# A selective scan's once-a-group work: stores behind loads in SyncE's order, two PSUM copies on another engine, running sums one pair later

### What does this kernel compute?

```python
dbc = jnp.einsum('bkcl,krc->bkrl', xs, x_proj_w)
dlt, b, c = (dbc[:, :, :R], dbc[:, :, R:R + N], dbc[:, :, R + N:])
dlt = jax.nn.softplus(jnp.einsum('bkrl,kdr->bkdl', dlt, dt_proj_w) + dt_proj_b[None, :, :, None])
dA = dlt[..., None] * A_log[None, :, :, None, :]
phi = jnp.exp(-jnp.cumsum(dA, axis=3))
dbx = dlt[..., None] * jnp.swapaxes(b, 2, 3)[:, :, None] * xs[..., None]
h = phi * jnp.cumsum(dbx / (phi + 1e-12), axis=3)
y = jnp.einsum('bkdln,bknl->bkdl', h, c) + Ds[None, :, :, None]
```

### What does the change do?

SyncE's stores of a group's parts come one step later, and behind that step's load of exponents. The two copies out of PSUM (`copy_dbc`, `copy_bc`) run on ScalarE at the end of its step in place of VectorE; the zero fill of a short group's padding becomes an activation with scale 0. The running sums follow pairs 4, 5 and 6 of the step in place of 3, 4 and 5.

```diff
             for s_ in range(FROM, UNTIL):
-                if (g := due(s_, PART_LEAD - 1)) is not None:
-                    store_parts(g)
                 if real(s_ + 4):
                     load_z(s_ + 4)
+                if (g := due(s_, PART_LEAD - 2)) is not None:
+                    store_parts(g)
...
+            def copy_dbc(g):
+                act.wait_ge(dbc_mm, g + 1)
+                if g:
+                    act.wait_ge(dt_mm, TILES * g)
+                    act.wait_ge(bc_mm, g)
+                if width[g] < held[g]:
+                    link(act, pads, nc.scalar.activation(dbc[:, width[g]:held[g]], s.ident[0:DBC, 0:held[g] - width[g]],
+                                                         ACT.Copy, scale=0.0))
+                src = ps_z[0:DBC, at["dbc", g, 0] % 2, 0:width[g]]
+                nc.scalar.activation(dbc[:, 0:width[g]], src[:, ::-1] if g // GPK % 2 else src, ACT.Copy
+                                     ).then_inc(dbc_copied, 1)
+
+            def copy_bc(g):
...
+                if g >= 2:
+                    act.wait_ge(w_done, 8 * first[g - 1])
+                nc.scalar.activation(bc[0:ROWS, g % 2, 0:n, :],
+                                     ps_z[0:ROWS, at["bc", g, 0] % 2, 0:n * 64].rearrange("p (c m) -> p c m", m=64),
+                                     ACT.Copy).then_inc(bc_copied, 1)
...
                     copy_y((s_ - 2) // 2)
+                if (g := due(s_, DBC_LEAD)) is not None:
+                    copy_dbc(g)
+                if (g := due(s_, BC_LEAD)) is not None:
+                    copy_bc(g)
                 if (g := due(s_, DT_LEAD)) is not None:
                     softplus(g)
...
-            def copy_dbc(g):
-                dve.wait_ge(dbc_mm, g + 1)
...
-            def copy_bc(g):
...
-                    if g is not None and p in (3, 4, 5):
-                        running_sum(g, p - 3)
+                    if g is not None and p in (4, 5, 6):
+                        running_sum(g, p - 4)
                     if g is not None and p == 7:
                         keep_sums(g)
-                if (g := due(s_, DBC_LEAD)) is not None:
-                    copy_dbc(g)
-                if (g := due(s_, BC_LEAD)) is not None:
-                    copy_bc(g)
```

More of the change, by code:

```diff
@@ L570, in gain @@
                                      scale=-1.0).then_inc(g_done, 1)
+            def copy_dbc(g):
[10 more added lines that the diff above has]
+            def copy_bc(g):
+                n = held[g] // ROWS
+                act.wait_ge(bc_mm, g + 1)
+                act.wait_ge(set_up, 2)
+                if g >= 2:
[3 more added lines that the diff above has]
+                                     ACT.Copy).then_inc(bc_copied, 1)
             def copy_y(ci):
```

### Where does the old version spend its time?

One profiled execution on the slowest core, in us unless ns is written; L12 is line 12 of the kernel. 1 busy time (PEld: TensorE's weight loads), 2 busy tenths in 40 slices (PEclk: granted clock), 3 DMA queues, 4 the chain that ended last, 5 costly groups with the idle time before them and its releaser, 6 DMA issues. The chain is left out here.

```text
span 2634.1 us, 31667 instructions
## 1 busy us (share of the span) xinstructions
PE 2166.7 (82%) x8970; PEld 1328.2 (50%) x8970; DVE 2111.6 (80%) x5372; ACT 1795.3 (68%) x2381; POOL 1589.4 (60%) x1387
## 2 busy tenths in 40 slices
PE   6588888988888888888888888888888884689996
PEld 3244444545445545444454444444554442479982
DVE  7389899889988988998898998998994598543336
ACT  2288788777877877787787877888892643423336
POOL 3557777677777767768777776777775274000001
PEclk9689899899999989899898998999999987789996
DMA  2321221122122112212211212212111100102011
GB/s 63 133 57 26 48 48 42 27 54 53 21 54 49 32 35 56 51 21 55 48 34 40 55 28 45 54 29 43 39 24 50 27 0 0 36 0 52 23 43 31
DMA packets 229023, 107.01 MB, mean 41 GB/s; under 512 B 193379, under 2 KB 224923, under 8 KB 227416
## 3 DMA queue, kind: packets, MB, share of 16 engines
q1 hardware_dynamic: 228576, 104.36, 18.2%
q0 software_dynamic: 112, 0.53, 0.1%
q10 hardware_dynamic: 168, 0.12, 0.0%
HBM read 74.74 MB, written 30.21 MB: 40 GB/s over the span
## 5 line engine op out<-in xcount | busy, mean ns | idle before, releaser
L481 PE MATMUL n_ps_s<-s_u,s_tri 123*123 123x384 f32 (+1 forms) x2432 | 1098.6, 539 | 154.7 <-DVE s_u L747 153.2
L747 DVE SCALAR_TENSOR_TENSOR s_u<-s_phi,n_bc,n_ps_s 123x192 f32<-123x192 f32 x2432 | 885.0, 404 | 106.7 <-PE n_ps_s L481 106.0
L737 DVE SCALAR_TENSOR_TENSOR s_u<-s_u,n_bc,n_ps_x 122x192 f32<-122x192 f32 x2432 | 885.8, 404 | 16.5 <-issue 11.2
L645 POOL TENSOR_TENSOR n_half<-s_u 122x384 f32<-122x384 f32 x608 | 631.3, 1046 | 411.0 <-DVE s_u L747 405.3
L552 ACT ACTIVATE s_phi<-n_ps_z 123x512 f32<-123x512 f32 x912 | 527.7, 595 | 320.8 <-PE n_ps_z L451 317.5
L481 PEld LDWEIGHTS n_ps_s<-s_u,s_tri 123*123 123x123 f32 (+1 forms) x2432 | 386.6, 198 | 394.6 <-issue 201.8
L564 ACT ACTIVATE s_u<-s_phi,s_eps 122x1024 f32<-122x1024 f32 x456 | 522.4, 1146 | 0.0
L451 PEld LDWEIGHTS n_ps_z<-n_ad,n_z 96*123 96x123 bf16 x1824 | 255.3, 151 | 445.5 <-issue 261.6
L451 PE MATMUL n_ps_z<-n_ad,n_z 96*123 96x256 bf16 x1824 | 374.6, 301 | 124.8 <-issue 87.9
L569 ACT ACTIVATE s_u<-s_u 122x1024 f32<-122x1024 f32 x456 | 465.6, 1058 | 0.0
L649 POOL TENSOR_TENSOR n_half<-n_half 122x384 f32<-122x384 f32 x304 | 318.8, 1049 | 11.9
(11 more groups left out here) (210 smaller groups left out, 2396.2 us busy)
## 6 DMA issues: line engine op xcount, KB each, us to landing
n_z<-zc_scratch SPq DMA_DIRECT2D x912, 45.8 KB, 2.8
zc_scratch<-n_parts SPq DMA_DIRECT2D x48, 366.0 KB, 3.1
n_xg<-xi_scratch SPq DMA_DIRECT2D x15, 732.0 KB, 5.1
s_tw<-in_tw SPq DMA_DIRECT2D x8, 648.0 KB, 4.7
xi_scratch<-s_phi SPq DMA_DIRECT2D x3, 1152.0 KB, 4.2
xi_scratch<-s_u SPq DMA_DIRECT2D x3, 1152.0 KB, 8.2
p_ti<-in_ti SPq DMA_DIRECT2D x8, 432.0 KB, 3.9
zc_scratch<-n_parts SPq DMA_DIRECT2D x12, 274.5 KB, 2.7
```

The costliest lines, as they stand in the source:

```text
L481: nc.tensor.matmul(ps_s[0:ROWS + 1, i % 3, 0:2 * E], s.tri[0:n, :], xs[0:n, j % B, p * 2 * E:(p + 1) * 2 * E], start=True, stop=True).then ...
L645: p_.tensor_tensor(half[:, i, :], x[:, 0:2 * E], x[:, 2 * E:4 * E], ALU.add).then_inc(halved, 1)
L737: ins = v_.scalar_tensor_tensor(by_gd(xs[0:ROWS, j % B, n * E:(n + 1) * E]), by_state(gs[0:ROWS, j % 2, :], n), scalar(j, ROWS, 0, n), by_ ...
L747: ins = v_.scalar_tensor_tensor(by_gd(xs[0:ROWS + 1, j % B, n * E:(n + 1) * E]), by_state(phi[0:ROWS + 1, j % PR, :], n), scalar(j, ROWS + ...
```

### How fast was the old version?

| | before |
|---|---|
| time, median of 3 (lowest to highest) | 2634.81 us (2634.2 to 2639.14) |
| profiled execution: its time, its span | 2636.78 us, 2634.1 us |
| VectorE busy | 2111.6 us, 80% |
| TensorE busy | 2166.7 us, 82% |
| ScalarE busy | 1795.3 us, 68% |
| GpSimd busy | 1589.4 us, 60% |
| granted TensorE clock, mean | 0.909 |
| running sums (L778), busy; idle before them | 71.3 us; 28.4 us, ended by GpSimd's product (L618) |

### What happened to the run time?

New time over old: 0.9564, so faster.

The changed kernel takes 2521.1 us (2518.88 to 2522.54), against 2634.95 us for the kernel before in the same runs: 113.9 us less, a ratio of 0.9564 with a 95% interval of 0.9547 to 0.9581. It is faster, and 6 us above the predicted 2515 us.

The account below looks back on a forecast made before the run. VectorE was taken to set the scan's pace. Stall 75 to 90 us, copies 38 and sums perhaps 5 gave 118 to 133 us, less 5 to 10 taken back by TensorE and ScalarE: 2515 us, range 2475 to 2565.

Parts of the forecast that it names:

- The main cause: In the scan, exponent loads held behind SyncE's stores: nearly the whole stall goes, 19 groups at 4 to 5 us, 75 to 90 us.
- 5 to 10 us that TensorE and ScalarE would take back: Taken off the summed gain, since these two engines are nearly as loaded as VectorE: some 5 to 10 us.
- the load which is held now has time in hand: At SyncE's moved stores: the next exponent load still has two steps before it is used.
- The copies: PSUM copies moved to ScalarE: of 3.3 us a group on VectorE some 2 stay gained, 19 x 2 = 38 us.
- half of the 2.3 us of waiting: After two pairs of states VectorE meets it again, since triangles stand behind the same matmuls in TensorE's order.
- The running sums: Later sums on VectorE remove at most the 12 us or so they wait for GpSimd's product, perhaps 5 us.
- the stall: VectorE standing still in the scan while TensorE's exponents wait for a held load; 75 to 90 us expected to go.
- The strongest way to a slower kernel: ScalarE copies late behind exponent passes, triangles held 2 us at 38 copies (76 us), stall moves: 2700 us; slower 0.03.

### Why was the prediction right?

**The main cause.** The kernel became 113.9 us faster mainly because SyncE no longer held one exponent load behind the wait for a group's last split part. With the stores moved alone the kernel took 2543.38 us against 2635.26 us: 91.9 us of the 113.9. Before, that load was sent at 1007.0 us, when GpSimd was done; TensorE's exponents began 4.4 us late, and VectorE, which sets the pace, stood still for 3.78 us, then 0.32 us more and 0.79 us at the next step:

```profile
1016.31 0.74 DVE L747 SCALAR_TENSOR_TENSOR s_u<-s_phi,n_bc,n_ps_s 123x192 f32<-123x192 f32 x2 [0.32 <-PE n_ps_s L481]
...
1024.34 0.74 DVE L737 SCALAR_TENSOR_TENSOR s_u<-s_u,n_bc,n_ps_x 122x192 f32<-122x192 f32 x2 [0.79 <-issue]
```

That is 4.9 us in the group shown. Over the whole kernel, with the stores moved alone, VectorE's waits ahead of the weighing fell from 106.7 to 28.2 us and ahead of the driving from 16.5 to 6.1 us: 88.9 us. The prediction counted 19 groups at 4 to 5 us and put this term at 75 to 90 us: right in mechanism, and 2 us low at its upper end. It also took off 5 to 10 us that TensorE and ScalarE would take back; nothing of that shows, since 88.9 us of waits gave 91.9 us of time.

SyncE took its list in order here, so that a store which wasn't ready held the load behind it. The Trainium skill says where such a wait sits (DMA: Bandwidth & Descriptors, Anatomy of one DMA): the DMA engines wait on no semaphore; the sequencer that issues does, before it sends anything. The trace agrees: the last exponents out of the load's buffer had ended at 981.2 us, and the load left at 1007.0 us, 0.5 us after GpSimd's last part.

The prediction also said that the load which is held now has time in hand. That is shown: with the stores merely put behind the load the kernel took 2541.12 us, with the stores merely a step later 2539.18 us. Either half of the edit alone is enough, since either hands the wait to a load that is used a step (about 10.4 us) later.

**The copies.** The prediction said that ScalarE takes the copies over at no cost of its own, that they cost VectorE 3.3 us in each of 19 groups, and that half of the 2.3 us of waiting in this comes back in late triangles (the sums over positions that the weighing needs), so that 38 us stay. The mechanism was right and the size too large: with the stores already moved, the copies brought 23.5 us (2543.38 to 2519.86 us). The term that was mis-sized is mainly the start of the sum. 19 groups at 3.3 us are 63 us, but while the scan ran the copies cost VectorE 53.3 us (18.9 us busy, 34.4 us waiting): the prediction took the 13 full groups for all, and the four that end a direction waited only 1.4 us each (5.6 us). What came back is close to the 25 us that the prediction took off: the weighing waited 24.9 us more (28.2 to 53.1 us), and the driving 2.6 us more (6.1 to 8.7 us).

Of the 24.9 us, the timeline has about 19 us right behind the projection, 18 waits of 0.6 to 1.2 us, where the prediction put them. The other 6 us stand behind softplus a step later, where it did not look. There ScalarE had waited 0.8 us a group for TensorE ahead of softplus; with the copies on it, it no longer does, and TensorE's own wait for softplus grew from 5.4 to 17.9 us (in 280 to 1940 us). That the lost slack is what delays these triangles fits the numbers, but no run shows it by itself.

Alone, the copies brought only 7.4 us (2627.91 against 2635.26 us). The gains don't add: 91.9 + 7.4 + 0 is 99 us, not 113.9. Most of the 16 us between the copies' two values can be placed in the timelines. About 10 us sit at the held load, which hid a part of the copies: with the copy of B and C gone, VectorE reached the late triangles sooner and waited 4.14 us for them in place of 3.78 in the group shown, and 85 in place of 75 us in all. Some 6 us more sit behind softplus, where the waits grew by 12 us in place of 6; why they grew more there is not shown.

**The running sums.** The prediction gave the later running sums perhaps 5 us. They are worth nothing: alone 2636.29 against 2635.26 us (ratio 0.9995 to 1.0014), and 2521.1 us with them against 2519.86 us without. The step that failed is that a wait removed from VectorE is a gain. With the sums moved alone they became 11 us shorter and waited 11 us less, but the triangles behind softplus were late all the same; one pair of states later the sums no longer covered that lateness, and the weighing waited 24.4 us more (106.7 to 131.1 us). The wait changed its name.

**The sum.** 91.9 + 23.5 and nothing for the sums is 115 us, against 113.9 measured. The predicted 118 to 133 less 5 to 10 us came within 6 us of the time because the copies and the sums were put too high by some 20 us, while the stall was put too low and a loss of 5 to 10 us was taken off. The main mechanism was foreseen; that the sum came so close is partly luck, since these errors largely cancel.

The strongest way to a slower kernel, ScalarE reaching its copies late and holding TensorE's triangles, did not happen: in the groups seen ScalarE waits for TensorE at both copies (2.63 and 0.87 us), and TensorE's exponents wait for the copies themselves no longer than they did on VectorE (8.1 + 4.1 us in the kernel after in 280 to 1940 us, 9.1 + 5.6 us with the stores alone).

### What carries over to other kernels?

On a queue that issues transfers in program order, look for the wait that ends last and ask what stands behind it: a transfer that is not ready must not stand ahead of one that is needed at once, but it may stand ahead of one with a step in hand. The sign in a profile is TensorE "waiting" for issue once a period, just after another engine finishes something that it doesn't use. A wait of the engine that sets the pace is only worth removing if what it waited for was not also late for the next instruction; do one part alone to see which waits only change their name.

### What did the runs show of the hardware?

VectorE's running sum and GpSimd's additions slow each other. Two stretches of the kernel after, on both engines:

```profile
1007.14 1.23 DVE L784 TENSOR_TENSOR_SCAN n_dt<-n_dt,n_cum_last 128x488 f32<-128x488 f32 x1
...
1009.08 1.02 POOL L671 TENSOR_TENSOR n_half<-s_u 122x384 f32<-122x384 f32 x1 [1.93 <-DVE s_u L773]
...
1009.57 1.57 DVE L784 TENSOR_TENSOR_SCAN n_dt<-n_dt,n_cum_last 128x488 f32<-128x488 f32 x1
1010.06 1.89 POOL L675 TENSOR_TENSOR n_half<-n_half 122x384 f32<-122x384 f32 x1
...
1015.36 1.00 POOL L675 TENSOR_TENSOR n_half<-n_half 122x384 f32<-122x384 f32 x1
```

A sum of the same shape takes 1.23 us with GpSimd idle and 1.57 us beside the end of one addition and the start of the next, and that next one takes 1.89 in place of 1.00 us. In the kernel before, the first sum of a group fell on two additions:

```profile
966.44 2.87 POOL L645 TENSOR_TENSOR n_half<-s_u 122x384 f32<-122x384 f32 x2
966.52 1.97 DVE L778 TENSOR_TENSOR_SCAN n_dt<-n_dt 128x488 f32<-128x488 f32 x1 [0.77 <-POOL s_low L618]
```

This is why the sums became shorter when they came a pair later. The Trainium skill has a cause that fits (GPSIMD Engine Reference, 1. Specifications): GpSimd's interfaces to SBUF are shared with VectorE, with contention where a VectorE instruction has two SBUF inputs, as this sum has. The trace agrees, and shows that both pay.

The late load also slowed TensorE afterwards. The kernel before in stretches (length; busy and count of TensorE, its weight loads, VectorE, ScalarE, GpSimd; granted clock; DMA):

```profile
1004.00:1008.00 4.00, 2.92 (x14) 1.59 (x12) 4.00 (x13) 2.93 (x4) 4.00 (x3) 1.00 0.42 142
1008.00:1012.00 4.00, 0.00 (x0) 0.00 (x0) 2.82 (x9) 0.00 (x0) 3.92 (x5) 0.75 0.73 143
1012.00:1014.50 2.50, 2.30 (x7) 1.61 (x8) 0.00 (x0) 1.09 (x2) 2.34 (x3) 0.50 1.07 321
```

The granted clock is 1.00 ahead of the 4 us without a matmul and 0.75 in their mean; the exponents and triangles that VectorE waits for then run at 0.50, the lower level of 1.2 GHz. So a missed load cost its lateness and, for a few microseconds, slow matmuls. The change does not end this everywhere: behind softplus the kernel after still has it.

```profile
1001.00:1003.00 2.00, 1.39 (x7) 0.69 (x6) 1.27 (x5) 1.78 (x2) 1.05 (x1) 0.89 0.00 0
1003.00:1005.50 2.50, 1.67 (x4) 1.04 (x5) 0.60 (x2) 1.85 (x4) 2.50 (x2) 0.50 0.00 0
```

VectorE stands still from 1003.60 to 1005.84 us, the 2.24 us ahead of its first sum, and most of this lies in the stretch at 0.50. TensorE had stood still there first, for a bank that ScalarE had yet to read:

```profile
1001.89 1.28 ACT L543 ACT_TABLE_LOAD   x1
...
1003.18 1.08 ACT L552 ACTIVATE s_phi<-n_ps_z 123x512 f32<-123x512 f32 x2
...
1003.83 0.69 PE L451 MATMUL n_ps_z<-n_ad,n_z 96*123 96x256 bf16 x2 [1.44 <-ACT s_phi L552]
```

ScalarE reads it only after loading its function table anew behind softplus, 1.28 us; another load of 1.28 us stands ahead of softplus, at 998.07 us. What these two loads a group cost the kernel was not tried.
